# PSUM operands in three edge passes, and four consecutive edges per partition, in a four-layer graph network

## The diff under test

It has two parts.

1. VectorE's instructions with two tensor inputs get one of them from PSUM in the passes "max", "rel" and "mix". In "max" the row of numbers for the one-hot comparison is copied to a PSUM bank once. In "rel" the running maximum, the difference, the maximum of both and the running sum read the bank of scores; the scale of the scores goes into the matmul's constants, ScalarE's copy of the scores is only for the store, and the last exponential is written over the scores in their bank. There are two banks of scores in place of one, and one for the projection in place of two; a bank of scores is held until its running sum is made. The stages of TensorE and VectorE are put in a new order. In "mix" two results are written in place in PSUM.
2. A partition holds four consecutive edges of a batch. The first-row loads and the row stores move four rows in one piece per partition, the transposes write and read every fourth column, and the lists of gather indices are reordered once, through TensorE, into DRAM. This holds in all edge passes, "gat" and "sum" too.

```diff
+    K.scales = sb(c, "scales", [P, P])          # float(P) ** -0.5; K.rules is multiplied by it too
...
# make_indices: three lists instead of two, turned to the order of the edges
+        @block.tensor
+        def _(pe):
+            pe.wait_ge(spread, 1)
+            for n in range(3):
+                for q in range(GROUPS):
...
+                    for c in range(4 * q, min(4 * q + 4, CH)):
+                        w = min(P, NT - c * P)
+                        ins = pe.transpose(pt[g % 2][0:w, (c % 4) * P:(c % 4 + 1) * P],
+                                           columns[n][:, c * P:c * P + w], K.ident[:, :])
+                    ins.then_inc(flipped, 1)
...
# edge_pass
+        ps = [K.bank(t, f"{name}_ps{n}") for n in range(2 if soft else 1)] if fills else None
+        pw = K.bank(t, f"{name}_pw") if kind == "rel" else None
+        piota = K.bank(t, f"{name}_piota") if kind == "max" else None
...
+        def tile_of(ap, j):
+            return ap[:, :].rearrange("f (p t) -> f t p", t=T)[:, j, :]
...
-                sp.dma_start(ix[s.k][:, :], idx[:, bass.ds(s.n * T, T)]).then_inc(s_ix[s.k], 16)
+                sp.dma_start(ix[s.k][:, :], at_edges(idx, s).rearrange("(p t) -> p t", t=T)).then_inc(s_ix[s.k], 16)
...
-                                 .rearrange("(t p) f -> p t f", p=P)).then_inc(s_in[s.k], 16)
+                                 .rearrange("(p t) f -> p t f", t=T)).then_inc(s_in[s.k], 16)
...
-                    ins = pe.transpose(bank[:, j * P:(j + 1) * P], g[s.k][:, j, :], K.ident[:, :])
+                    ins = pe.transpose(tile_of(bank, j), g[s.k][:, j, :], K.ident[:, :])
...
# score, "rel"
                     pe.wait_ge(sced, done(s, NS))
+                    pe.wait_ge(summed, done(s, NS))
...
-                    pe.matmul(bank[:, :], K.ones[:, :], prod[s.k][:, :], start=True, stop=False)
+                    pe.matmul(bank[:, :], K.scales[:, :], prod[s.k][:, :], start=True, stop=False)
...
# TensorE's order, "rel"
-                run(pe, NB, RING, [(turn_first, 2), (turn, 2), (project, 0), (turn_back, -2), (score, 2)])
+                run(pe, NB, RING, [(turn, 3), (turn_first, 3), (project, 0), (turn_back, -2), (score, 2)])
...
+            def running_max_rel(s):
+                dve.wait_ge(sced, done(s))
+                dve.wait_ge(weighed, done(s, 1))
+                dve.wait_ge(s_in[s.k], 16 * n_in * (s.turn + 1))
+                dve.tensor_tensor(mprev[s.k][:, 0:1], o[s.prev][:, B - 1:B], cap[s.k][:, 0:1],
+                                  ALU.min).then_inc(edged, 1)
+                dve.wait_ge(edged, done(s))
+                dve.tensor_tensor_scan(mprev[s.k][:, 1:B], ps[s.k % NS][:, 0:B - 1], cap[s.k][:, 1:B],
+                                       mprev[s.k][:, 0:1], ALU.max, ALU.min).then_inc(maxed, 1)
+            def difference_rel(s):
+                dve.wait_ge(maxed, done(s))
+                dve.wait_ge(relued_a, done(s, RING))
+                dve.tensor_tensor(d[s.k][:, :], ps[s.k % NS][:, :], mprev[s.k][:, :],
+                                  ALU.subtract).then_inc(diffed, 1)
...
# sum_weights
+                weights = ps[s.k % NS] if kind == "rel" else a[s.k]
+                dve.tensor_tensor_scan(ss[s.k][:, :], grow[s.k][:, :], weights[:, :],
                                        ss[s.prev][:, B - 1:B], ALU.mult, ALU.add).then_inc(summed, 1)
...
# one_hot_targets, "max" (and the same for onehi)
-                dve.tensor_tensor(onelo[s.k][:, :, :], K.iota[:, :].unsqueeze(1).to_broadcast([P, T, P]),
+                dve.tensor_tensor(onelo[s.k][:, :, :], piota[:, 0:P].unsqueeze(1).to_broadcast([P, T, P]),
...
# attention, mix_weigh, mix_sum, "mix"
-                dve.tensor_tensor(d[s.k][:, :], scr[s.k][:, :], spread[s.k][:, :], ALU.subtract).then_inc(diffed, 1)
+                dve.tensor_tensor(d[s.k][:, :], scr[s.k][:, :], pf[s.k % NF][:, :], ALU.subtract).then_inc(diffed, 1)
...
-                dve.tensor_tensor(am[s.k][:, :], pg[s.k % NG][:, :], at[s.k][:, :], ALU.mult).then_inc(weighed, 1)
+                dve.tensor_tensor(pg[s.k % NG][:, :], pg[s.k % NG][:, :], at[s.k][:, :], ALU.mult).then_inc(weighed, 1)
...
-                dve.tensor_tensor_scan(o[s.k][:, :], keep[s.k][:, :], am[s.k][:, :],
+                dve.tensor_tensor_scan(o[s.k][:, :], keep[s.k][:, :], pg[s.k % NG][:, :],
...
# VectorE's order, "rel"
-                run(dve, NB, RING, [(running_max, 0), (fill, 2), (difference, 0), (key_query, 2), (one_hot, 2),
-                                    (sum_weights, -1), (top, 0)])
+                run(dve, NB, RING, [(running_max_rel, 0), (difference_rel, 0), (top, 0), (fill, 2), (key_query, 2),
+                                    (one_hot, 2), (sum_weights, 0)])
...
# scores_in (ScalarE), "rel": it no longer waits for VectorE's readers of the scores
-                    act.activation(sc[:, 1 + B * s.k:1 + B * (s.k + 1)], ps[s.k % NS][:, :], ACT.Copy,
-                                   scale=float(P) ** -0.5).then_inc(sced, 1)
+                    act.activation(scout[s.k][:, :], ps[s.k % NS][:, :], ACT.Copy).then_inc(sced, 1)
...
# exps
-                act.activation(a[s.k][:, :], a[s.k][:, :], ACT.Exp, scale=-1.0).then_inc(exped, 1)
+                if kind == "rel":
+                    act.wait_ge(weighed, done(s))
+                    act.wait_ge(sced, done(s))
+                weights = ps[s.k % NS] if kind == "rel" else a[s.k]
+                act.activation(weights[:, :], a[s.k][:, :], ACT.Exp, scale=-1.0).then_inc(exped, 1)
...
-                act.dma_start(rows_out[bass.ds(s.n * B, B), :].rearrange("(t p) f -> p t f", p=P),
+                act.dma_start(rows_out[bass.ds(s.n * B, B), :].rearrange("(p t) f -> p t f", t=T),
```

More of the change, by code:

```diff
@@ L286, in make_indices @@
     with ExitStack() as t:
-        src, rel8, rel32, rows0, rows3, cur, prev, flat32, dst, hi, lo = (
+        src, rel8, rel32, cur, prev, flat32, dst, hi, lo = (
             sb(t, f"i_{n}", [P, NT], I32) for n in
-            ("src", "rel8", "rel32", "rows0", "rows3", "cur", "prev", "flat32", "dst", "hi", "lo"))
+            ("src", "rel8", "rel32", "cur", "prev", "flat32", "dst", "hi", "lo"))
         keep, cap, relb = (sb(t, f"i_{n}", [P, NT], BF16) for n in ("keep", "cap", "relb"))
         iota_i = sb(t, "iota_i", [P, P], I32)
+        columns = [sb(t, f"i_columns{n}", [P, NT]) for n in range(3)]
+        edge_order = [sb(t, f"i_order{n}", [P, CH, P], I32) for n in range(3)]
+        pt = [K.bank(t, f"i_pt{n}") for n in range(2)]
+        spread, flipped, ordered = K.sem(t, "i_spread"), K.sem(t, "i_flipped"), K.sem(t, "i_ordered")
         in_rows, in_marks, stored = K.sem(t, "i_in_rows"), K.sem(t, "i_in_marks"), K.sem(t, "i_stored")
         made, iotas, chain = K.sem(t, "i_made"), K.sem(t, "i_iotas"), K.sem(t, "i_chain")
+        GROUPS = -(-CH // 4)
         block = K.phase(t)
@@ L439, in edge_pass @@
         first = ring("first", (P, T, P)) if fills else None
-        spread = ring("spread") if fills else None
+        spread = ring("spread") if fills and kind != "mix" else None
         keep = ring("keepr", dt=BF16) if kind in ("sum", "mix") else None
@@ L443, in edge_pass @@
         if soft:
-            sc = sb(t, f"{name}_sc", [P, 1 + RING * B])
+            sc = sb(t, f"{name}_sc", [P, 1 + RING * B]) if kind == "gat" else None
             mprev, d, grow, a, ss = (ring(x) for x in ("mprev", "d", "grow", "a", "ss"))
@@ L487, in edge_pass @@
         sced = S("sced")
+        edged = S("edged")
         maxed = S("maxed")
@@ L578, in turn_first @@
                 pe.wait_ge(s_in[s.k], 16 * n_in * (s.turn + 1))
-                pe.wait_ge(filled, done(s, NF))
+                if kind == "mix":
+                    pe.wait_ge(filled, done(s, 1))
+                    pe.wait_ge(diffed, done(s, NF))
+                else:
+                    pe.wait_ge(filled, done(s, NF))
                 for j in range(T):
-                    ins = pe.transpose(pf[s.k % NF][:, j * P:(j + 1) * P], first[s.k][:, j, :], K.ident[:, :])
+                    ins = pe.transpose(tile_of(pf[s.k % NF], j), first[s.k][:, j, :], K.ident[:, :])
                 ins.then_inc(turned_first, 1)
@@ L657, in fill @@
                     dve.wait_ge(scored, done(s, RING))
-                dve.tensor_tensor_scan(spread[s.k][:, :], cap[s.k][:, :], pf[s.k % NF][:, :],
-                                       spread[s.prev][:, B - 1:B], ALU.min, ALU.max).then_inc(filled, 1)
+                out = pf[s.k % NF] if kind == "mix" else spread[s.k]
+                carry = pf[s.prev % NF] if kind == "mix" else spread[s.prev]
+                dve.tensor_tensor_scan(out[:, :], cap[s.k][:, :], pf[s.k % NF][:, :],
+                                       carry[:, B - 1:B], ALU.min, ALU.max).then_inc(filled, 1)
             def key_query(s):
@@ L693, in top @@
                 dve.wait_ge(back, done(s, RING))
```

(17 more changed lines are left out.)

81 lines of the change are left out of this document (48 added, 33 removed).

## What the kernel has to compute

```python
edge_index = jnp.stack([src, dst])
x = _layernorm(x + _L0_gnn_ref(x, ..., src, dst, edge_type_8))
x = _layernorm(x + _L1_gnn_ref(x, edge_index, ...))
x = _layernorm(x + _L2_gnn_ref(x, ..., src, dst))
x = _layernorm(x + _L3_gnn_ref(x, ..., src, dst, edge_type_32, ...))
# L0: a maximum over the edges of a target
hw = jnp.einsum('ni,rio->rno', h, weight)
agg = segment_max(hw[rel, src] + bias[rel], dst)      # 0 for a target without edges
out = relu(hw[-1] + agg + bias[-1])
# L1: a mean
mean = segment_sum((x @ W.T + b)[in_node], out_node) / jnp.maximum(counts, 1.0)[:, None]
out = relu(mean)
# L2: attention with four heads
e = leaky_relu(el[src_idx] + er[dst_idx], 0.2)
a = jnp.exp(e - segment_max(e, dst_idx)[dst_idx])
alpha = a / segment_sum(a, dst_idx)[dst_idx]
out = segment_sum(ft[src_idx] * alpha[:, :, None], dst_idx) + bias
# L3: softmax over the edges of the same target and relation, four rules
k_base = k_node[src] + k_rel[edge_type] + Wk_b
scores = (jnp.sum(q * k_base, axis=-1)[:, None] + q @ v_rule.T) * scale
attn = softmax of scores over seg = edge_type * n_nodes + dst
msg = proj[src, edge_type] * attn.mean(axis=-1)[:, None]
out = relu(layernorm(segment_sum(msg, dst) + bias) * ln_gamma + ln_beta)
```

## Baseline

| what | value |
|---|---|
| timed runs, median (lowest to highest) | 13474.55 us (13470.43 to 13480.87) |
| span of the profiled execution, which is all the time that its page gives | 13464.2 us |
| GpSimd busy over the span | 9955.9 us (74%) |
| VectorE busy | 8548.6 us (63%) |
| TensorE matmuls busy | 7812.7 us (58%) |
| ScalarE busy | 4795.7 us (36%) |
| DMA packets under 2 KB | 2750680 of 3139828 |
| stretch 5400 to 6500 us, pass "gat": VectorE busy | 1087.07 of 1100 us |
| stretch 5400 to 6500 us, pass "gat": GpSimd busy | 899.26 of 1100 us |

### Profiler output for the unedited kernel

One profiled execution on the slowest core, in us unless ns is written; L12 is line 12 of the kernel. 1 busy time (PEld: TensorE's weight loads), 2 busy tenths in 40 slices (PEclk: granted clock), 3 DMA queues, 4 the chain that ended last, 5 costly groups with the idle time before them and its releaser, 6 DMA issues. The chain is left out here.

```text
span 13464.2 us, 179167 instructions
## 1 busy us (share of the span) xinstructions
PE 7812.7 (58%) x32597; PEld 5034.8 (37%) x32597; DVE 8548.6 (63%) x12005; ACT 4795.7 (36%) x9290; POOL 9955.9 (74%) x8654
## 2 busy tenths in 40 slices
PE   6444444433333346666666667777777766666662
PEld 3333333333333224444444334444444424344441
DVE  5444444422222259999999657787788726666667
ACT  0111111211111135555555445555555542222223
POOL 1777776677777568888888558888888867777775
PEclk9555555555555568888888889898989887777776
DMA  7555555666666435555555578888888878888885
GB/s 250 128 127 127 126 127 122 183 184 184 184 185 184 113 106 139 138 139 139 138 139 139 173 233 246 245 253 251 250 253 254 249 266 233 238 238 241 240 243 148
DMA packets 3139828, 2543.07 MB, mean 189 GB/s; under 512 B 599380, under 2 KB 2750680, under 8 KB 3139736
## 3 DMA queue, kind: packets, MB, share of 16 engines
q1 hardware_dynamic: 1685048, 1038.24, 27.6%
q10 hardware_dynamic: 1176576, 930.34, 20.8%
q0 software_dynamic: 278112, 573.54, 17.5%
HBM read 1371.79 MB, written 1169.10 MB: 189 GB/s over the span
## 5 line engine op out<-in xcount | busy, mean ns | idle before, releaser
L554 POOL DMA_INDIRECT e_g<-table,e_ix x6272 | 7509.0, 1197 | 2215.7 <-issue 1846.3
L574 PE MATMUL e_pg<-ident,e_g 128*128 128x128 f32 x7840 | 1752.4, 364 | 3651.4 <-DMA e_g<-table,e_ix 2813.0
L574 PEld LDWEIGHTS e_pg<-ident,e_g 128*128 128x128 f32 x7840 | 1185.4, 184 | 4115.7 <-issue 1992.0
L849 ACT ACTIVATE e_out<-e_po 128x512 f32<-128x512 f32 x1960 | 1156.3, 590 | 3671.9 <-PE e_po L609 3579.4
L658 DVE TENSOR_TENSOR_SCAN e_spread<-e_capr,e_spread,e_pf 128x512 f32<-128x512 bf16 x1176 | 1494.2, 1271 | 1007.6 <-PE e_pf L581 967.3
L554 POOL DMA_INDIRECT e_g<-table_rel,e_ix x1568 | 1655.4, 1056 | 506.2 <-issue 438.7
L609 PE MATMUL e_po<-ident,e_o 128*128 128x128 f32 x7840 | 1666.1, 353 | 18.0 <-ACT e_out L852 8.6
L609 PEld LDWEIGHTS e_po<-ident,e_o 128*128 128x128 f32 x7840 | 1332.0, 190 | 611.2 <-issue 575.4
L736 DVE TENSOR_TENSOR_SCAN e_o<-e_keepr,e_o,e_pg 128x512 f32<-128x512 bf16 x392 | 501.6, 1279 | 1465.5 <-PE e_pg L574 1465.5
L736 DVE TENSOR_TENSOR_SCAN e_o<-e_capr,e_o,e_pg 128x512 f32<-128x512 bf16 x392 | 501.5, 1279 | 1050.8 <-PE e_pg L574 1009.3
L591 PE MATMUL e_ps<-e_gs,left 128*128 128x512 f32 x784 | 514.8, 743 | 900.0 <-DVE e_spread L658 896.6
(11 more groups left out here) (175 smaller groups left out, 12694.0 us busy)
## 6 DMA issues: line engine op xcount, KB each, us to landing
rows<-e_out ACTq DMA_DIRECT2D x1176, 256.0 KB
e_first<-first_rows SPq DMA_DIRECT2D x1176, 256.0 KB
e_capr<-cap SPq DMA_DIRECT2D x1568, 128.0 KB
rows_rel<-e_out ACTq DMA_DIRECT2D x392, 512.0 KB
rows_gat<-e_out ACTq DMA_DIRECT2D x392, 264.0 KB
table_rel<-n_wide ACTq DMA_DIRECT2D x200, 512.0 KB
e_g<-table,e_ix POOLq DMA_INDIRECT x6272
e_keepr<-keep SPq DMA_DIRECT2D x784, 128.0 KB
```

The lines of the kernel that those rows point to most:

```text
L554: pool.indirect_dma_start(g[s.k][:, j, :], None, table, bass.IndirectOffsetOnAxis(ix[s.k][:, j:j + 1], 0)).then_inc(s_g[s.k], 16)
L574: ins = pe.transpose(bank[:, j * P:(j + 1) * P], g[s.k][:, j, :], K.ident[:, :])
L849: ins = act.activation(out[s.k][:, :, 0:P], po[0][:, :].rearrange("p (t f) -> p t f", f=P), ACT.Copy)
```

## Measured

New time over old: 0.9643, so faster.

The kernel after takes 12987.96 us (median of 4 runs, 12976.86 to 13003.48) against 13472.49 us (also the median of 4): ratio 0.9643, 95% interval 0.9631 to 0.9654. The forecast was 13,080 us.

What follows compares the result with a forecast made beforehand. GpSimd's gathers, held off SBUF by VectorE's two-SBUF-input instructions, were taken to bound four passes ("gat": VectorE). 75 + 172 + 180 - 30 = 397 us off gave 13,080 us, range 12,840 to 13,340.

Steps and rivals of the forecast that it cites:

- "max": 75 us off were forecast: In "max", one PSUM input brings the gather to about 944 ns, 4 x 0.048 us a batch, 75 us over 392 batches.
- "mix": 172 us forecast: In "mix", one PSUM input brings the gather from 1054 to about 944 ns, 4 x 0.11 us a batch, 172 us.
- The step that took the whole saving of an engine as the saving of the pass: In "mix", GpSimd's gather saving of 4 x 0.11 us a batch was counted in full as 172 us off.
- "rel": 180 us forecast: In "rel", gathers freed by PSUM operands, then another bound at 6.7 us a batch: 0.47 us a batch, some 180 us off.
- The new loop through the score banks: In "rel": running sum 1.27, next scores some 2.3, copy 0.6, four activations 4 x 0.61; 6.6 us, with handovers 6.7.
- "sum" and "gat" do not move: "sum" was already at the 944 ns gather; "gat" is bound by VectorE, 1087 of 1100 us busy, and keeps two SBUF inputs.
- Longer DMA pieces free nothing that binds: In "rel", the DMA queues, 0.82 busy, get longer pieces and do not bind.
- The index lists: Reordering the lists of gather indices costs some 30 us, estimated from transposes and copies of such sizes.
- The way to the other side: "rel" loop reaches 8.2 us a batch, 400 us more, against 250 gained elsewhere, 30 set-up: 13,650 us; slower given 0.09.

## Review

### Why the prediction was right, and where its steps were off

The main cause of the measured 3.6% is that GpSimd's gathers are no longer held up, or in "rel" much less, by VectorE's instructions with two SBUF inputs. A gather is GpSimd's load of 128 rows by a list of indices, four to a batch of 512 edges. GpSimd set the pace of "max", "rel" and "mix", with gathers of 992, 1494 and 1054 ns on average; they now take 943 to 944 ns in all three, the time that they had in "sum" all along. It was forecast so, with 13,080 us against 12,988 measured. What shows it is an added load: in the kernel after, with one more scan per batch in two passes that GpSimd bounds, the pass whose scan has both inputs in SBUF took 148.4 us longer, all of it in the gathers (GpSimd busy 1626.8 us against 1478.4), and the pass whose scan has one input in PSUM took 1.3 us longer, though VectorE had 457.6 us more work there.

The Trainium skill says the same on the page "SBUF — State Buffer", under "Who interferes with whom": VectorE with two SBUF inputs contends with a GpSimd instruction that reads SBUF, and with at most one SBUF input, outside its two-port modes, it does not. The two scans agree. In its section "Summary: rules for kernel authors" the page also says that whichever issues second is fully blocked until the first finishes. The gather was: in the stretch of "rel" looked at in the kernel before it took 3.68 us, until 0.76 us after the third such instruction in a row. VectorE was not, as far as the trace shows: with SBUF operands put back in "rel", a difference with two SBUF inputs that began 0.23 us after the start of a gather began as soon after its running maximum, and took as long (0.69 us), as it does after the change with one input in PSUM. There the measurement decides.

Point by point:

- **"max": 75 us off were forecast, 72.5 measured.** The pass went from 2028.8 to 1956.3 us, the length of "sum" (1956.0). With the old layout of edges and all else as after the change it took the same 1956.3, so the operands alone made it.
- **"mix": 172 us forecast, 121.5 measured.** The gathers gave back what was said: GpSimd was busy 1654.5 us before and 1478.3 after, 176.2 less. But 55 us of that came back as other waits. In 800 us of the pass GpSimd's idle time rose from 183.1 to 215.3 us, with the index loads at 25.0 us (before 13.7) and TensorE's transposes at 12.3 (before 5.2). A result written in place also holds its bank until the scan has read it, for which TensorE waited 4.2 us of those 800; which of these waits makes the 55 us was not tested. The step that took the whole saving of an engine as the saving of the pass was mis-sized by 50 us.
- **"rel": 180 us forecast, 292.7 measured, and the reason was only partly right.** The forecast let the PSUM operands free the gathers and gave the new order of stages no part in that; order and banks stood in it only as a new loop. But the order does most of it by itself: with that order alone on VectorE and TensorE, and SBUF operands, one score bank and the old layout kept, "rel" fell from 2818.3 to 2606.2 us, 212.1 of the 292.7, and the kernel ran at 0.9839 of the time before. With layout, banks and order of the change and SBUF operands in "rel", it took 2557.2 us; the PSUM operands take off the last 31.6. The 49.0 us between the two came with the second score bank, the layout and a one-column instruction ahead of the running maximum, and were not taken apart. What the order does to the gathers: before, running sum, maximum and running maximum followed each other without a pause for 3.05 us once a batch, and held one gather of the four (3.68 us in the stretch looked at). In the new order the maximum is elsewhere, the run is 2.44 us, a gather held by it took 2.89, and the mean comes down to 1159 ns with no operand moved. How much of the fall comes from the shorter run, and how much from gathers that now start at other moments, was not separated. That this alone is not enough was shown by another order of VectorE's stages on the kernel before: gathers of 1067 ns, but 8.04 us a batch, because TensorE turned the first rows behind the scores. The change's order also has those transposes a batch earlier; what that is worth alone was not measured.
- **The new loop through the score banks: 6.7 us a batch forecast, 6.44 measured.** In the timeline of the kernel after it is there link by link:

```profile
9500.94 1.28 DVE L777 TENSOR_TENSOR_SCAN e_ss<-e_grow,e_ss,e_ps 128x512 f32<-128x512 f32 x1 [0.27 <-ACT e_ps L895]
...
9502.33 1.10 PE L648 MATMUL e_ps<-e_prod,scales 128*128 128x512 f32 x2 [0.15 <-issue]
...
9504.22 0.38 PE L650 MATMUL e_ps<-e_hot,other 32*128 32x512 bf16 x1
...
9504.72 0.60 ACT L873 ACTIVATE e_scout<-e_ps 128x512 f32<-128x512 f32 x1 [1.42 <-PE e_ps L650]
...
9505.21 0.62 ACT L886 ACTIVATE e_grow<-e_d 128x512 f32<-128x512 f32 x1
9505.73 0.62 ACT L887 ACTIVATE e_a<-e_d 128x512 f32<-128x512 f32 x1
9506.25 0.62 ACT L889 ACTIVATE e_grow<-e_grow 128x512 f32<-128x512 f32 x1
...
9506.77 0.59 ACT L895 ACTIVATE e_ps<-e_a 128x512 f32<-128x512 f32 x1
...
9507.39 1.28 DVE L777 TENSOR_TENSOR_SCAN e_ss<-e_grow,e_ss,e_ps 128x512 f32<-128x512 f32 x1 [0.17 <-ACT e_ps L895]
```

  The term that was too long is ScalarE's: the copy and four activations start 0.5 us apart and overlap, 2.64 us from 9504.72 to 9507.36, where 0.6 + 4 x 0.61 = 3.04 were counted. But the loop is not the only thing of that length. With the copy in it cut from 0.60 to 0.18 us a batch fell only from 6.44 to 6.42 us, while TensorE's wait for the loaded row marks grew from 31.7 to 126.7 us in 800; and VectorE is busy 2345.5 of 2525.6 us, 93% (before 79%). That is 5.98 us a batch, where the forecast took 5.7. Which of these would give way last is not shown.
- **"sum" and "gat" do not move: right**, 0.5 and 0.0 us. In "gat" the gathers are held up still (2134.2 us over 1567, 1362 ns), but VectorE is busy 2568.7 of 2611.7 us there and bounds the pass.
- **Longer DMA pieces free nothing that binds: right for the whole kernel.** With the layout alone the kernel ran at 1.0004 (0.9994 to 1.0014), and with all but the layout at 0.9639 (0.9623 to 0.9655), the gain of the whole change. By pass it does show, in one profiled execution each: put on top of the rest, the layout took 19.6 us off "mix" (2043.0 to 2023.4) and put 18.7 us on "rel" (2506.9 to 2525.6); put on the kernel before, it took 6.1 off "mix" and put 31.6 on "rel" (2818.3 to 2849.9). Why "rel" gets longer was not tested.
- **The index lists: 30 us estimated, 10.9 measured.**
- **The way to the other side**, TensorE held by first-row transposes with 8.2 us a batch, did not happen in the change, but it is a real one. VectorE's stages in an order of their own, or PSUM operands with the old order, ran at 8.04 and 8.46 us a batch, and the kernel took 13837.6 and 13993.5 us. In the second, the new use of PSUM made the loss itself: the score bank was held until the last stage of the order.

The time ended 92 us below the forecast: "rel" was 113 us better, the set-up 19 better, "mix" 50 worse and the phases between the passes 13 worse (with 0.5 and 2.5 us in "sum" and "max"), and the medians differ by 21.5 us more than the two profiled executions from which the passes are read (484.5 against 463.0).

### What to carry to other kernels

Where GpSimd issues the gathers and sets the pace, compare the mean time of one gather between stages; where it is above its lowest value, look in the timeline for VectorE instructions with two SBUF inputs over the long ones. There are two cures: read one input from PSUM where it is anyway, or order the stages so that such instructions do not follow each other without a pause. Both can have a price in held banks and longer loops, so check which stage frees the bank and which engine waits for it before you count the gain; an engine's saving is the pass's only as far as the next wait.

### What the runs showed of the hardware that was not expected

- A held gather waits for the whole unbroken run of VectorE's two-SBUF-input instructions, not for one of them: the gathers looked at took 3.68 us under three in a row, 2.89 under two and, with the extra scan in "sum", 1.84 under one. Each ended 0.76 us after the last of them.
- So the mean does not follow from the sum of that time. The same four such instructions (running maximum, difference, maximum, running sum) in "rel" gave a mean of 1494 ns before, 1159 ns in the change's order and 1063 ns (1666.17 us over 1568 gathers) in the order with the one-hot rows last, though there the batch was also 8.04 us long.
- The extra scan of 1.26 us with two SBUF inputs cost a batch 148.4 / 392 = 0.38 us, not its own length. A gather that starts soon after the scan waits for nearly all of it (1.84 us). One that was under way when the scan began kept its time (0.95), and the next one was held only for what was left of the scan (1.18):

```profile
3002.55 1.26 DVE L814 TENSOR_TENSOR_SCAN e_extra<-e_oneb,e_onea 128x512 f32<-128x512 f32 x1
3002.73 1.84 POOL L603 DMA_INDIRECT e_g<-table,e_ix  x1 [0.30 <-issue]
...
3007.37 0.95 POOL L603 DMA_INDIRECT e_g<-table,e_ix  x1 [0.30 <-issue]
...
3007.79 1.26 DVE L814 TENSOR_TENSOR_SCAN e_extra<-e_oneb,e_onea 128x512 f32<-128x512 f32 x1
3008.62 1.18 POOL L603 DMA_INDIRECT e_g<-table,e_ix  x1 [0.30 <-issue]
```

- VectorE's one-hot instruction in "rel", which has one SBUF tensor as input, held up no gather: gathers are at 943 ns on average after the change with it in every batch.
- TensorE's mean granted clock in "rel" rose from 0.90 to 0.99, that is, it was at the lower of its two levels (1.2 and 2.4 GHz) for less of the time, with matmuls busy 77% of the pass before and 82% after. What of the gain in "rel" this made was not separated; in "max", where it was 0.50 before and after, it has no part in the gain.
